# Two butterfly levels to TensorE, two draw passes, gate weights and moments prepared in layer 0, and a new order of scans and routing

**Profiler page.** The page is one execution under the profiler, slowest core; times in us unless marked ns, Lnnn a source line. Parts: engine busy times, 40 slices in busy tenths (PEclk is TensorE's granted clock), DMA queues, the critical chain, the costliest instruction groups (busy, mean ns, idle before and its releaser), DMA issues. The chain is left out here.

```text
span 3556.4 us, 45391 instructions
## 1 busy us (share of the span) xinstructions
PE 3152.5 (89%) x16145; PEld 2457.8 (69%) x16145; DVE 1874.8 (53%) x3938; ACT 1258.9 (35%) x2814; POOL 1657.9 (47%) x1444
## 2 busy tenths in 40 slices
PE   2999999899999989999999999998582699898986
PEld 0777777777777868777777877877372566566654
DVE  6555555645565564555565565565569713333130
ACT  2344444333344333443342443433431122222222
POOL 3366657624464543545453354455321343443543
PEclk9999999999999999999999999999686799999998
DMA  5533223441122242221224221120741386776776
GB/s 160 185 113 104 101 88 109 133 149 66 65 73 83 92 128 95 78 89 55 71 98 151 83 78 66 60 72 30 273 145 62 99 220 177 178 218 166 196 189 131
DMA packets 212381, 420.67 MB, mean 118 GB/s; under 512 B 21056, under 2 KB 95424, under 8 KB 209600
## 3 DMA queue, kind: packets, MB, share of 16 engines
q1 hardware_dynamic: 193472, 373.73, 31.2%
q0 software_dynamic: 18688, 44.05, 6.8%
HBM read 309.09 MB, written 108.56 MB: 117 GB/s over the span
## 5 line engine op out<-in xcount | busy, mean ns | idle before, releaser
L728 POOL TENSOR_SCALAR probs<-probs,comb 128x512 f32<-128x512 f32 (+3 forms) x384 | 222.8, 589 | 1041.2 <-DVE comb L685 1041.0
L840 ACT ACTIVATE probs<-score_ps,neg_max 128x640 f32<-128x640 f32 (+7 forms) x512 | 374.8, 738 | 481.9 <-DVE neg_max L691 481.9
L691 DVE TENSOR_REDUCE neg_max<-score_ps 128x2 f32<-128x256 f32 (+7 forms) x256 | 347.3, 1357 | 115.9 <-PE score_ps L962 115.5
L733 POOL TENSOR_TENSOR probs<-probs 128x512 f32<-128x512 f32 (+3 forms) x384 | 384.7, 1017 | 10.7
L737 POOL TENSOR_TENSOR out_root<-out_root,neg_half 128x16 f32<-128x16 f32 x128 | 372.9, 2914 | 5.3 <-DVE out_root L668 5.3
L763 ACT ACTIVATE attT<-turn_ps 128x512 fp32r<-128x512 f32 (+3 forms) x384 | 189.3, 493 | 471.8 <-PE turn_ps L871 469.0
L593 DVE TENSOR_TENSOR layer_sum<-product_ps,layer_sum 128x512 f32<-128x512 f32 x384 | 263.0, 685 | 36.3 <-PE product_ps L40 30.8
L959 PE MATMUL score_ps<-keys_all,queries_all 64*128 64x512 f32 (+3 forms) x2304 | 276.4, 363 | 0.0
L580 DVE TENSOR_TENSOR attT<-turn_ps,attT 128x512 fp32r<-128x512 f32 (+3 forms) x384 | 212.9, 554 | 110.1 <-ACT attT L763 107.4
L638 DVE SCALAR_TENSOR_TENSOR hidden<-gate_tanh,product_ps 128x512 f32<-128x512 f32 x128 | 88.1, 688 | 298.6 <-ACT gate_tanh L805 298.6
L959 PEld LDWEIGHTS score_ps<-keys_all,queries_all 64*128 64x128 f32 x2304 | 186.2, 185 | 67.1 <-issue 30.7
(11 more groups left out here) (241 smaller groups left out, 7404.1 us busy)
## 6 DMA issues: line engine op xcount, KB each, us to landing
w_qk<-weights_split SPq DMA_DIRECT2D x48, 512.0 KB, 4.4
w_gate<-weights_split SPq DMA_DIRECT2D x48, 512.0 KB, 3.3
w_up<-weights_split SPq DMA_DIRECT2D x48, 512.0 KB, 3.5
w_down<-weights_split SPq DMA_DIRECT2D x48, 512.0 KB, 6.2
e_gate_up<-in_w_gate_dram SPq DMA_DIRECT2D x64, 384.0 KB, 3.9
e_gate_up<-in_w_up_dram SPq DMA_DIRECT2D x64, 384.0 KB, 5.1
e_down<-in_w_down_dram SPq DMA_DIRECT2D x64, 384.0 KB, 4.6
values_by_head<-hidden_split SPq DMA_DIRECT2D x32, 512.0 KB, 3.3
```

What stands on the lines that cost most here:

```text
L691: dve.tensor_reduce(nmax[:, i % 2, :], score_tile(i % NT), AX.X, ALU.max, negate=True)\
L728: pool.tensor_scalar(PR[:, r, 1, c], PR[:, r, 1, c], comb[:, i % 4:i % 4 + 1], 1.0, ALU.mult, ALU.mult)\
L733: pool.tensor_tensor(PR[:, r, 0, c], PR[:, r, 0, c], PR[:, r, 1, c], ALU.add).then_inc(s_comb, 1)
L840: act.activation(PR[:, i % 2, q, 0:(j + 1) * P], score_tile(j)[:, q, :], ACT.Exp, bias=nmax[:, i % 2, q:q + 1], accum_out=sums[:, i % 16, ...
```

**Old kernel.**

| | us |
|---|---|
| median of 3 runs (3558.53 to 3561.99) | 3558.89 |
| profiled execution | 3558.2 |
| its span | 3556.4 |
| busy in the span: TensorE | 3152.5 (89%) |
| VectorE | 1874.8 (53%) |
| GpSimd | 1657.9 (47%) |
| ACT | 1258.9 (35%) |
| Hadamard stage | 0 to 70.5 |
| layer 0 | 70.5 to 2511 |
| tail up to the first projection | 2512 to 2617 |
| up to the first expert's silu | 2824.7 |
| up to the last expert's silu | 3524.0 |
| end | 3556.4 |

**Reference program.**

```python
xn = _layernorm(x)
x = x + attention(xn) + ffn(xn)          # ffn: fwht(silu(xn@W1.T) * (xn@W3.T)) @ W2.T, H = 2048
xn = _layernorm(x)
x = x + recurrence(xn) + experts(xn)
# recurrence
r = silu(x @ Wr); f = sigmoid(x @ Wf); c = silu(x @ Wc)
_, h = associative_scan(combine, (f, c), axis=1)     # h_t = f_t h_(t-1) + (1 - f_t) c_t
y = r * rmsnorm(h, ln_scale) @ Wo
# experts: E 64, K 8, F 192, CAP 128
scores = softmax(xf @ router_w.T); topk_w, topk_idx = top_k(scores, 8)
pos = (cumsum(onehot(topk_idx)) * onehot).sum(-1) - 1; valid = pos < CAP
hmid = silu(xb @ w_gate) * (xb @ w_up); yb = hmid @ w_down      # per expert, its rows xb
out[token] += yb[slot] * topk_w
```

**Modification.**

- Hadamard: two butterfly levels remain; the other two are made by TensorE as sums of four chunks with plus and minus the matrix (`h_r`, new `h_n`), 128 matmuls; eight buffers for high and low parts instead of two.
- Layer 0: in batch 1, every fourth step splits one of 16 pieces of W_f, W_c, W_r and W_o (load at step 4n, split one step later, store two later) into `gates_d`. VectorE takes the LN2 moments of each finished tile of Y in the tail slots; SyncE stores them to `mv_d`.
- Tail: no statistics and no weight preparation but the router's; moments and split weights are loaded. The logits of batches 0 to 2 come from plain fp32 matmuls without low parts.
- Draws: 16 rounds on the first 1024 keys (`early`), as soon as batches 0 and 1 are in, then 16 rounds on 1152 (the 128 drawn and the rest). The mask and the gate multiply go from VectorE to GpSimd.
- Plan: routing comes first and scans are taken when no routing operation can be; the first batch's scans 00 and 01 are forced into slots of their own; a gate's factors are made only when the previous scan is done. All 8 outputs of batch 0 lie ahead of the first expert.
- Expert slots: ahead of the hidden product stand at most two wide scan operations; the low part of the gated tile is made on VectorE; `rec_out` holds eight tiles, and `yadd` adds four at a time.

The diff, cut to its core ("..." for what is left out):

```diff
-    LEVELS = int(math.log2(NC))
+    LEVELS = int(math.log2(CB))
...
-        hi = sb("had_hi", [P, 2, CB * ND], F32R)
-        lo = sb("had_lo", [P, 2, CB * ND], F32R)
+        h_n = sb("had_minus", [P, P], F32R)
+        hi = sb("had_hi", [P, 2 * NB, CB * ND], F32R)
+        lo = sb("had_lo", [P, 2 * NB, CB * ND], F32R)
...
+        def later_piece(b, i, at):
+            return i // 4 if b == 1 and 0 <= i < STEPS and i % 4 == at else None
...
+                    if b is not None and i == STEPS + TAIL_SLOTS - 1:
+                        sp.wait_ge(s_ag2, (b + 1) * NT)
+                        sp.dma_start(mv_d[b], mv2[:, :, :].rearrange("p t n -> p (t n)")).then_inc(s_mvst, 16)
+                    n = later_piece(b, i, 0)
+                    if n is not None:
...
+                            sp.wait_ge(s_rst, 16 * n)
...
+                    n = later_piece(b, i, 2)
+                    if n is not None:
+                        sp.wait_ge(s_rl, n + 1)
+                        sp.dma_start(gates_d[n % KT][:, n // KT * 2 * D:(n // KT + 1) * 2 * D],
+                                     stage[:, 1:3, :].rearrange("p a n -> p (a n)")).then_inc(s_rst, 16)
...
+                    if b is not None and 0 <= i - STEPS - 1 < NT:
+                        t = i - STEPS - 1
...
+                        dve.bn_stats(stats2[:, :], Y[:, t, :]).then_inc(s_bn2, 1)
+                        dve.wait_ge(s_bn2, b * NT + t + 1)
+                        dve.bn_aggr(mv2[:, t, :], stats2[:, :]).then_inc(s_ag2, 1)
...
+                for r in range(6 * (b - 1), min(6 * b, ROUNDS)) if b else ():
+                    yield ("early", r), 2.6
+            yield ("zsum",), 2.4
             for r in range(ROUNDS):
-                yield ("draw", r), 4.9 if r + 1 < ROUNDS else 2.4
+                yield ("draw", r), 3.0 if r + 1 < ROUNDS else 1.5
...
+                if o == 1:
+                    yield ("due", 0, 0), 0
+                    yield ("gap",), 8.0
...
-                        if ok and (turn % 3 == 0 or not scans):
+                        if ok:
...
-                    if scans and not (took and room <= 0):
+                    if scans and scans[0][0:2] in gates_at and not took:
...
-                    ahead = len(scans) // 3 if e is not None else 0
+                    ahead, cost = 0, 0.0
+                    while e is not None and ahead < len(scans) and cost < 1.6:
+                        cost += scan_cost(scans[ahead][2])
+                        ahead += 1
...
+                        if v[0] == "zsplit":
+                            o, t = v[1:]
+                            dve.wait_ge(s_zh, o * NT + t + 1)
+                            dve.tensor_tensor(Z[:, t % 2, 1], gated_tile(t), Z[:, t % 2, 0].bitcast(F32), ALU.subtract)\
+                               .then_inc(s_zl, 1)
...
+                        if v[0] == "mask":
+                            pool.wait_ge(s_sum, 1)
+                            pool.tensor_tensor(ex[:, :, :], ex[:, :, :], sel[:, :, :], ALU.mult).then_inc(s_sum, 1)
...
-                            pool.dma_start(tile_rows(out, TURNS[o], 2 * q, 2).rearrange("(t p) n -> p t n", p=P), Y[:, q % 2],
+                            pool.dma_start(tile_rows(out, TURNS[o], 4 * q, 4).rearrange("(t p) n -> p t n", p=P), Y[:, q],
                                            accum_op=ALU.add).then_inc(s_chain, 16)
...
+                        if b < batches - 1:
+                            pe.wait_ge(s_tth, tt["head", b, 4 * h + 3] + 1)
+                            for k in range(KT):
+                                ins = pe.matmul(RT[:, :], xn[:, 0, k * P:(k + 1) * P], plain[:, k, h * D:(h + 1) * D],
+                                                start=(k == 0), stop=(k == KT - 1))
```

More of the change, by code:

```diff
@@ L132, in _ @@
                         if q:
-                            low((q - 1) * NB + level)
+                            for k in range(NB // LEVELS):
+                                low((q - 1) * NB + level * (NB // LEVELS) + k)
                 for k in range(NB):
@@ L186, in layer0 @@
-def layer0(nc, x, wqk, wvT, woT, lam, w1T, w3T, w2p, ident_d, mask_d, v_d, split_d, x2, batches):
+                    for g in range(NB):
+                        pe.wait_ge(s_lo, q * NB + g + 1)
+                        h = h_n if bin(k & g).count("1") % 2 else h_r
+                        n = (q * NB + g) % (2 * NB)
+                        pe.matmul(ps[:, i % 2, :], h[:, :], hi[:, n, :], start=(g == 0), stop=False)
+                        ins = pe.matmul(ps[:, i % 2, :], h[:, :], lo[:, n, :], start=False, stop=(g == NB - 1))
@@ L1162, in stream @@
         def stream():
[L1164 removed]
+            yield ("router",), 0
             for b in range(batches):
@@ L1223, in schedule, with previous @@
             scans, done, asked = deque(), {}, {}
-            made, n, busy = [], 0, 0.0
+            made, n, busy, room = [], 0, 0.0, 0.0
             started = None
             ready = {"keep": -1, "mask_turn": {}, "route": 0}
-            cols_at, turn_at, zmul_wait = {}, {}, {}
+            cols_at, turn_at, zmul_wait, gates, gates_at = {}, {}, {}, deque(), {}
+            def previous(og):
+                return (og[0], 0) if og[1] else (og[0] - 1, 1)
             later = []
@@ L1271, in schedule @@
                         break
+                if gates and (gates[0][0] + gates[0][1] == 0 or previous(gates[0]) in done):
+                    gates_at[gates[0]] = s
+                    items.append(("gates",) + gates.popleft())
                 busy = busy + allowed - spent if e is not None else 0.0
@@ L1298, in schedule @@
                                 later.append((s + 1, ("exp",)))
-                            if k == "gate":
+                            if k == "zsum":
+                                later.append((s + 1, ("mask",)))
+                            if k == "den":
                                 later.append((s + 1, ("gatestore",)))
@@ L1335, in tail @@
                     tt[v] = len(tt)
+                    if v[0] == "turn" or v[1] == batches - 1:
+                        low[v] = len(low)
                 if v[0] in ("proj", "outp"):
@@ L1759, in scatter @@
                                             compute_op=ALU.add).then_inc(s_chain, 16)
-                head_root(0)
+                for b in range(batches):
+                    head_root(b)
                 opened = False
@@ L2031, in item @@
                             ins = three_products(pe, dst, [Z[:, t % 2, part, k, :] for part in range(2)],
-                                                 [W_o[:, part, k * D:(k + 1) * D] for part in range(2)], k == 0, k == KT - 1)
+                                                 [W_o[:, k, part, :] for part in range(2)], k == 0, k == KT - 1)
                         ins.then_inc(s_ppf, 1)
@@ L2110, in transformer @@
     with nc.cleanup_on_exit():
[L2111 removed]
+        layer0(nc, x, wqk, wvT, woT, lam, w1T, w3T, w2p, ident, mask, v_d, split_d, (wf, wc, wr, wo), ln_scale,
+               gates_d, mv_d, out, batches)
     with nc.cleanup_on_exit():
[L2113 removed]
+        tail(nc, rwT, ident, rev, pcol, w_gate, w_up, w_down, gates_d, mv_d, out, table, out, batches)
 def by_partition(w):
```

392 lines of the change are left out of this document (184 added, 208 removed).

**Outcome.** New time over old: 0.9733, so faster.

The changed kernel takes 3466.95 us (median of 4 runs, 3462.05 to 3470.34) against 3560.44 us of the kernel before on the same chip: 0.9733 of it, 95% interval 0.9714 to 0.9751, so 93 us less. The forecast was 3443 us, within 3400 to 3500.

A forecast was written before the change was run, and what follows sets the result against it. TensorE bounds most of the span; gains lie in the VectorE-bound Hadamard stage, tail and expert-slot stalls. Terms -13 + 2 + 3 + 1 - 1.5 - 7.6 + 0 - 105 + 4 = -117 give 3441; 2 given back: 3443 us, range 3400 to 3500.

The forecast's parts named there:

- Hadamard: First stage: two butterfly levels leave VectorE for dense TensorE matmuls, ending near 57 instead of 70.5 us: -13, between -18 and +4.
- rival B: Hadamard stage: matmuls stay at the lower clock level, waiting for VectorE's pieces: +17, 3460 us; chance 0.08.
- Layer 0: Layer 0 up to the tail: weight pieces, LN2 moments and their store lengthen it: +6.
- The term for the 16 pieces: Layer 0, batch 1: splitting 16 weight pieces costs TensorE 0.13 us each, as in batch 0: +2.
- the moments: Layer 0: statistics and joins on VectorE, hidden by waits for ACT except in the last batch: +3, between 0 and 28.
- Rival C: Layer 0: SyncE's waits before gate-piece loads and stores delay queued weight loads; 3603 us at 5 us per wait; chance 0.05.
- Start of the tail and heads: Tail before the first projection: statistics go (-1.5), weight preparation goes (-7.6), leaving about 21 us a batch.
- Before the first expert: First projection to first silu: shorter draw rounds offset seven more outputs and forced scans, 208 us: 0, between -20 and +20.
- Rival D: Before expert 0: VectorE loses 0.4 of GpSimd's working time to contention, 16 us if that is 40: 3459; chance 0.08.
- Expert phase: The 64 expert slots: eleven fewer products, and stalls falling from 115 to 39 us, make 594 us: -105.
- rival A: Expert slots: stalls return as VectorE's wait for high parts, 3.3 us in each of 15 slots, 50 us: 3493; chance 0.22.
- End: After the last silu: a 1 MB add instead of 0.5 MB precedes the last five scatters: +4, between 0 and 9.

The follow-up runs named there:

- e7: The changed kernel with the whole Hadamard stage of the kernel before (four butterfly levels, 32 matmuls): 3482.37 us, 15.4 us slower than the changed kernel.
- e1: The changed kernel with the high part, low part and store of W_o's four pieces in batch 1 one step later: 3461.63 us, 0.9720 of before.
- e10: The changed kernel with layer 0's LN2 moments (statistics and joins) replaced by two memsets of constants: 3465.99 us.
- e3: The kernel before with at most two wide scan operations ahead of the hidden product, instead of a third of the slot's: 3557.61 us, 0.9988 of before.
- e8: The kernel before with an expert slot's scan operations capped at 5.0 us by the planner's cost: 3534.31 us, 0.9921 of before.
- e9: The changed kernel without the 5.0 us cap on an expert slot's scan operations: 3491.16 us, 24 us above the changed kernel.
- e5: The changed kernel with the low part of the gated tiles made on GpSimd again: 3494.67 us (six runs), 28 us slower than the changed kernel.
- e6: The changed kernel with two tiles of rec_out to an add and two such buffers, as before: 3482.25 us, 15 us slower than the changed kernel.
- e4: The kernel before; where a scan begins, no scan operation stands ahead of the hidden product or the copy of the turned hidden: 3580.77 us, 1.0051 of before.
- e2: The changed kernel; where a scan begins, no scan operation stands ahead of the hidden product or the copy of the turned hidden: 3460.24 us, 0.9716 of before.

**Why the prediction was right, and which steps were not.**

The time lies in the range and the sign is right; the forecast was 24 us too low, and its reading of the largest term, the stalls, was wrong in part. Of the signs that it named, four failed: layer 0's length (2450.5, not within 6 of 2441), the heads of batch 1 (607.2 apart, not 597 to 601), the expert phase (616.6, not 594) and the idle time before the turn of e_hidden (18.0, not under 12). Those of the Hadamard stage, of the start of the tail and of the W_o products (4.0, under 12) came.

- **Hadamard** (-13, measured -15.2). After 18 matmuls at the lower of the two clock levels the other 110 ran dense at the higher one, much as assumed, and rival B's case did not come. VectorE's groups make 33 us, 35 forecast. e7 confirms the size, not the reason.
- **Layer 0** (+6, measured +9.2). The term for the 16 pieces was mis-sized: +2, taken as 0.13 us for a piece from batch 0, against 10.1 us in batch 1. Batch 0's pieces have no multiply on another engine between load and split. The four that have one cost it, 6.7 us of it by ACT's wait in that batch, 4.0 over the layer (e1). No cost of the moments (+3) was seen (e10), so the errors partly cancelled. Rival C's mechanism, SyncE's waits, did not show: the other twelve pieces go through the same queue, and the loss begins with the thirteenth (123.0 against 113.8 us over the steps of the last four, 0.3 ahead of them).
- **Start of the tail and heads** (-9.1, measured -9.5). The sum came: on the timeline the logits of one batch follow those of the one before after 20.9 and 20.7 us, 21 forecast. Its parts did not: the two plain logits take 5.2 and 3.7 us, where 5.4 to 7 were put down for both, and the columns take no time of their own. The second plain logit is 0.7 us longer than the second one of three products was (3.70 against 3.03).
- **Before the first expert** (0, measured +3.2). The sum held; its terms are taken apart in no run. Rival D's contention appeared, but in three operations of VectorE only: two-input ones of 128x512 took 1.89, 2.38 and 2.66 us beside GpSimd, where the same lines took 0.69, 0.68 and 1.05 without it. That is 4.5 us (2.8 in the kernel before), not 16; the widest ones there took 1.21 to 1.23 as in the earlier trace rows. One of the three, with GpSimd's operation beside it:

```profile
2728.52 2.75 POOL L1764 TENSOR_SCALAR forget<-forget 128x2048 f32<-128x2048 f32 x1 [9.81 <-ACT forget L1898]
2729.52 2.66 DVE L1594 TENSOR_TENSOR scan_diff<-cell 128x512 f32<-128x512 f32 x1
```

- **Expert phase** (-105, measured -82.7). The items left out make 30 us by the forecast's own prices. The step that failed is that of the stalls, "in slots 9, 18, 28, 37, 47 and 56 of before, a third of a slot's scan operations stood ahead of the hidden product on VectorE, about 62 us together", with "at most two wide ones" as the cure and nothing left of them. The trace of before has the hidden product as TensorE's wait in three of the six (9, 28 and 47, 29.5 us of stall); in 18, 37 and 56 (32.8 us) it is GpSimd's low part, which the forecast only "also counted", and slot 56 has no scan operation at all in the plan. And the order ahead of the hidden product is worth 5 us in the kernel before (e3). What cured these stalls is the 5 us cap on a slot's scans (22.5 us, e8, and 22.7, e9), the low parts on VectorE (29.9, e5, of which 9.8 are given back at the end) and the larger buffer with half the adds (26.0, e6, of which 7.3 are given back). The forecast had the last two as causes, too; for the adds it had 16 in the phase and 4 given back, too little. Undone one at a time these three make 78.6 us, more than the 53 us of stalls that went, so they overlap. What the forecast kept came smaller (the turns 17 us, 20 forecast; the chain of adds 2, 12 forecast), and what it put at nothing or too low came instead: a stall of 13.3 us with scan 11's factors in slot 4, forecast at 6.5, and those named under rival A.
- **End** (+4, measured +4.4). Right.
- **Rival A** (the stalls come back as another wait) came in part: 62 us of stalls where 39 were forecast. Its own mechanism hardly reached TensorE: VectorE waited 47.1 us for the high parts, but TensorE waited behind that twice, 2.0 us each (the W_o products of slots 35 and 56). What came back are scans that begin in the slot whose product or factors they need (slots 4, 13, 25 and 46, 24.4 us, 6.5 of it forecast), and the two W_o slots with 9.5.

**What to carry to other kernels.**

A wait that an in-order engine shows in one slot is a debt: before moving the operation behind which it stands, add up that engine's work in the slot and the next, because if it is more than the slot lasts, the wait only moves (e3, e4, e9). When a step is split off to other engines, price the whole chain between the load and the last part, not a part by its busy time: a multiply of 1.6 us on a busy GpSimd held ACT for up to 4.3. Judge an edit by the distance of landmarks up to the end, not by one row's idle time, which halved in e2 and e3 with hardly any gain, and not by one stage alone: of what e5 and e6 lost between the silus, 9.8 and 7.3 us came back behind the last one.

**What the runs showed of the hardware.**

- Beside GpSimd's operations VectorE's two-input operations took longer: 2.97 and 1.95 us of 128x1024 where it takes 1.23 otherwise (slot 4), and 1.89, 2.38 and 2.66 us of 128x512 where the same lines took 0.69, 0.68 and 1.05 without GpSimd. In one case VectorE had started first, and it was GpSimd's operation that was long (2.75 us, 1.9 elsewhere). VectorE's MAX8 of 1152 values, which has one input, took 1.30 to 1.36 us with and without GpSimd beside it. That agrees in direction with the rule of the Trainium skill (SBUF — State Buffer, section "SBUF: two separate sides") that was weighed in the prediction.
- An accumulating DMA of 1 MB held the next scatter for 10.0 to 12.7 us (six in after, median 11.3), one of 0.5 MB for 5.4 to 9.2 (eight in e6, median 8.1): an add cut in two saved about a quarter of its wait, and there were twice as many adds to wait for.
- The length of a batch in layer 0 moves by about 3 us when work in the batch ahead of it is shifted (batch 2 lasted 597.6 us in the changed kernel and 600.7 with e1's edit, with the same work). Effects of a few us in such a stage need landmarks on both sides and more than one trace.
